# A factorization-machine kernel: the left rows and 12 chunks of x by an int32 load of the sync engine beside GpSimd's converting loads

## The chip, the cores and the metric

The kernel runs on one core of a Trainium2 chip. The metric is device time in microseconds, the median of several executions; before the change it is 129.65 us. "Before" is the kernel without the change.

## The reference

```python
# r_x0: (1024, 12500) int32, values 0 or 1;  L0_rec_W: (12500, 16) float32
m = (x0 > 0).astype(W.dtype)
s = m @ W
q = m @ jnp.sum(W * W, axis=-1)
return 0.5 * (jnp.sum(s * s, axis=-1) - q)        # (1024,)
```

## The kernel before

The host lays x out transposed: 12500 fields go over 128 partitions as 97 chunks of 128 fields, each 1024 batch columns wide, and 84 fields are left over. These left rows are packed as 64 and 32 rows into `LEFT` = 768 columns. So x_dram is an int32 tensor of 128 rows, with 768 + 97 x 1024 columns; a chunk is 512 KB of int32. W is 99 blocks of 16 f32 columns.

Five engines run their own streams of instructions, tied by semaphores.

The sync engine (SP) issues the load of W (L106), then waits for the result and stores it (L108).

GpSimd (POOL) issues every load of x. They convert: int32 in HBM, bf16 in SBUF. The first brings the left rows and 14 chunks into `x_first` (L121); five more loads of 14 chunks (`HALF`) go in turn to the two halves of the buffer (L127), each issued once the masks of the load two before it are made, which is when its half is free. Blocks of 6 and 2 chunks follow (L117), and the tail (L136): the last 5 chunks, cut by groups of batch tiles (4, 2, 1, 1 tiles), so that the end can be closed tile by tile. The halves are named `x_first` and `x_half` in the profile.

VectorE (DVE) first turns W into `wq_parts` (L148 to L167): W and half the negated sum of its squares, each as three bf16 parts, 51 columns a chunk. Then it makes the masks (x > 0, bf16), all by one helper (L170): the left rows, then pairs of chunks (128 x 2048) into a ring of two slots, then the tail. `mask_ready` counts pair masks, and `mask_used` counts what TensorE is done with; a slot is written again only then. Last come the sums over the parts, the squares and the final sum (L201 to L227).

TensorE (PE) multiplies (L232): the mask of one batch tile (128 x 128) is the stationary operand and the 51 weight columns move, 8 products a chunk, 16 a pair, all into 8 PSUM banks, one for each batch tile. 792 products in all.

The order of service between the sync engine's queue and GpSimd's is left to the DMA engines.

Of the kernel before, what the change touches and what calls it, by code (L numbers as in the profile page):

```python
# [10 lines left out]
BF16 = mybir.dt.bfloat16  # L11
I32 = mybir.dt.int32

P = 128
BATCH = 1024
# [9 lines left out]
MAIN = CHUNKS - TAIL  # L25
LEFT_ROWS = (64, 32)
LEFT = sum(BATCH * rows // P for rows in LEFT_ROWS)
ALL_CHUNKS = CHUNKS + len(LEFT_ROWS)

HALF = 14
TURNS = 3
BLOCKS = [(0, 0, 6), (0, 6, 2)]

PAIR = 2
RING = 2
HALF_PAIRS = HALF // PAIR
PAIRS = MAIN // PAIR

# [4 lines left out]
def build(nc: bass.Bass, x: bass.AP, W: bass.AP, out: bass.AP):  # L45

    FACTORS = W.shape[2]
    COLS = FACTORS + 1
    assert MAIN == 2 * TURNS * HALF + sum(k for _, _, k in BLOCKS) and PAIRS % RING == 0

    with ExitStack() as ctx:  # L51
        def sb(name, shape, dt):
            return ctx.enter_context(nc.sbuf_tensor(name, shape, dt))

        def sem(name):
            return ctx.enter_context(nc.semaphore(name))

        x_first = sb("x_first", [P, LEFT + HALF * BATCH], BF16)
        x_left = x_first[:, 0:LEFT]
        x_half = [x_first[:, LEFT:LEFT + HALF * BATCH], sb("x_half1", [P, HALF * BATCH], BF16)]  # L60
        masks = sb("masks", [P, RING, PAIR * BATCH], BF16)
        x_tail = sb("x_tail", [P, TAIL * BATCH], BF16)
        mask_tail = sb("mask_tail", [P, TAIL * BATCH], BF16)
        mask_left = sb("mask_left", [P, LEFT], BF16)
# [10 lines left out]
        acc = ctx.enter_context(nc.psum_tensor("acc", [P, TILES, 512], F32))  # L75

        w_loaded = sem("w_loaded")
        half_loaded = [sem(f"half_loaded{h}") for h in range(2)]
        block_loaded = [sem(f"block_loaded{n}") for n in range(len(BLOCKS))]
        group_loaded = [sem(f"group_loaded{g}") for g in range(len(TILE_GROUPS))]  # L80
        prep_done = sem("prep_done")
        left_ready = sem("left_ready")
        mask_ready = sem("mask_ready")

        mask_used = sem("mask_used")
# [6 lines left out]
        CLOSE_STEPS = 6  # L92

        def block_start(n):
            return 2 * TURNS * HALF + sum(k for _, _, k in BLOCKS[:n])

        def group_place(g):

# [5 lines left out]
        @block.sync  # L104
        def _(sp):
            sp.dma_start(w[:, :, :], W).then_inc(w_loaded, 16)  # L106
            sp.wait_ge(close_done, CLOSE_STEPS)
            sp.dma_start(out, y[:, :]).then_inc(out_stored, 16)  # L108
            sp.wait_ge(out_stored, 16)

        @block.gpsimd
        def _(pool):

            def load_block(n):
                h, c, k = BLOCKS[n]
                at = LEFT + block_start(n) * BATCH
                pool.dma_start(x_half[h][:, c * BATCH:(c + k) * BATCH],  # L117
                             x[:, at:at + k * BATCH]).then_inc(block_loaded[n], 16)

            at = LEFT + HALF * BATCH  # L120
            pool.dma_start(x_first[:, :], x[:, 0:at]).then_inc(half_loaded[0], 16)  # L121
            for b in range(1, 2 * TURNS):
                if b >= 2:

                    pool.wait_ge(mask_ready, (b - 1) * HALF_PAIRS)
                at = LEFT + b * HALF * BATCH
                pool.dma_start(x_half[b % 2][:, :], x[:, at:at + HALF * BATCH]).then_inc(half_loaded[b % 2], 16)  # L127


            pool.wait_ge(mask_ready, (2 * TURNS - 1) * HALF_PAIRS)  # L130
            for n in range(len(BLOCKS)):
                load_block(n)
            for g in range(len(TILE_GROUPS)):
                a, size = group_place(g)
                at = LEFT + MAIN * BATCH + a
                pool.dma_start(x_tail[:, a:a + size], x[:, at:at + size]).then_inc(group_loaded[g], 16)  # L136

        @block.vector
        def _(dve):

            def w_part(t):
                return wq_parts[:, :, t, 0:FACTORS]

            def q_part(t):
                return wq_parts[:, :, t, FACTORS]

            dve.wait_ge(w_loaded, 16)
            nc.vector.tensor_copy(w_part(0), w[:, :, :]).then_inc(prep_done, 1)  # L148
            nc.vector.tensor_tensor(w_sq[:, :, :], w[:, :, :], w[:, :, :], ALU.mult).then_inc(prep_done, 1)  # L149
            dve.wait_ge(prep_done, 1)  # L150
            nc.vector.tensor_tensor(w_rest[:, :, :], w[:, :, :], w_part(0), ALU.subtract).then_inc(prep_done, 1)  # L151
            dve.wait_ge(prep_done, 3)
            nc.vector.tensor_copy(w_part(1), w_rest[:, :, :]).then_inc(prep_done, 1)  # L153
            dve.wait_ge(prep_done, 4)
            nc.vector.tensor_tensor(w_part(2), w_rest[:, :, :], w_part(1), ALU.subtract).then_inc(prep_done, 1)  # L155

            nc.vector.tensor_reduce(q[:, :], w_sq[:, :, :], AX_X, ALU.add).then_inc(prep_done, 1)  # L157
            dve.wait_ge(prep_done, 6)
            nc.vector.tensor_scalar(q_half[:, :], q[:, :], -0.5, None, ALU.mult).then_inc(prep_done, 1)
            dve.wait_ge(prep_done, 7)  # L160
            nc.vector.tensor_copy(q_part(0), q_half[:, :]).then_inc(prep_done, 1)
            dve.wait_ge(prep_done, 8)
            nc.vector.tensor_tensor(q_rest[:, :], q_half[:, :], q_part(0), ALU.subtract).then_inc(prep_done, 1)
            dve.wait_ge(prep_done, 9)
            nc.vector.tensor_copy(q_part(1), q_rest[:, :]).then_inc(prep_done, 1)
            dve.wait_ge(prep_done, 10)
            nc.vector.tensor_tensor(q_part(2), q_rest[:, :], q_part(1), ALU.subtract).then_inc(prep_done, 1)  # L167

            def make_mask(dst, src):
                return nc.vector.tensor_scalar(dst, src, 0.0, None, ALU.is_gt)  # L170

            def pair_mask(slot, h, c):
                src = x_half[h][:, c * BATCH:(c + PAIR) * BATCH]
                make_mask(masks[:, slot, :], src).then_inc(mask_ready, 1)

            dve.wait_ge(half_loaded[0], 16)
            make_mask(mask_left[:, :], x_left).then_inc(left_ready, 1)

            with dve.Fori(0, TURNS, 1) as turn:
                for h in range(2):  # L180
                    dve.wait_ge(half_loaded[h], (turn + 1) * 16)
                    for n in range(HALF_PAIRS):
                        k = h * HALF_PAIRS + n

                        dve.wait_ge(mask_used, turn * (2 * HALF_PAIRS) + (k + 1))  # L185
                        pair_mask(k % RING, h, n * PAIR)

            for b, (h, c, count) in enumerate(BLOCKS):
                dve.wait_ge(block_loaded[b], 16)
                for n in range(count // PAIR):  # L190
                    k = block_start(b) // PAIR + n
                    dve.wait_ge(mask_used, k + 1)
                    pair_mask(k % RING, h, c + n * PAIR)

            def tail_mask(g):
                a, size = group_place(g)
                dve.wait_ge(group_loaded[g], 16)
                make_mask(mask_tail[:, a:a + size], x_tail[:, a:a + size]).then_inc(tail_ready, 1)

            def add_parts(j, k):  # L200
                return nc.vector.tensor_reduce(  # L201
                    sums[:, j:j + k, :],
                    acc[:, j:j + k, 0:PARTS * COLS].rearrange("p j (t f) -> p j f t", t=PARTS),
                    AX_X, ALU.add)

            def half_square(j, k):
                half = sums[:, j:j + k, 0:FACTORS]
                return nc.vector.scalar_tensor_tensor(out=half, in0=half, scalar=0.5, in1=half, op0=ALU.mult,  # L208
                                                      op1=ALU.mult)


            tail_mask(0)
            tail_mask(1)
            dve.wait_ge(acc_done, 1)
            add_parts(0, 4).then_inc(close_done, 1)
            tail_mask(2)
            dve.wait_ge(close_done, 1)
            half_square(0, 4).then_inc(close_done, 1)
            tail_mask(3)
            dve.wait_ge(acc_done, 2)  # L220
            add_parts(4, 3).then_inc(close_done, 1)
            dve.wait_ge(acc_done, 3)
            add_parts(7, 1).then_inc(close_done, 1)
            dve.wait_ge(close_done, 4)
            half_square(4, 4).then_inc(close_done, 1)
            dve.wait_ge(close_done, 5)
            nc.vector.tensor_reduce(y[:, :], sums[:, :, :], AX_X, ALU.add).then_inc(close_done, 1)  # L227
# [82 lines left out]
```

## Time and profile before

| | |
|---|---|
| median of 3 runs | 129.65 us (128.84 to 129.71) |
| profiled execution | 129.94 us, its span 128.2 us |
| TensorE products | 38.2 us busy, 792 |
| VectorE | 47.5 us busy, 68 |
| GpSimd | 6.7 us busy, 16 |
| DMA queue 0 (GpSimd's loads) | 25.63 MB written as bf16 |
| DMA queue 1 (sync engine's) | 0.82 MB |
| read from HBM | 52.06 MB |

The span runs from the first to the last instruction; the execution's own time is 1.7 us longer. Bytes in the DMA tables are bytes as written, so a converting load reads twice as many. A DMA share of 1.00 means that all 16 engines of the core are busy; by the way their packets are recorded it can be a little above.

### The profile page before, as it was taken

The page shows a single profiled execution, that of the slowest core. Times are in us where ns is not written, and L with a number is a line of the kernel's source. Part 1 is how long each engine was busy: PE and PEld are TensorE (multiplying, and loading weights), DVE is VectorE, ACT ScalarE, POOL GpSimd, SP SyncE. Part 2 cuts the span into 40 slices and gives each one's busy share as a digit, 9 for nine tenths or more (in the row PEclk, how much of TensorE's full clock was granted, in tenths as well). Part 3 has the DMA queues.
Part 4 walks back from the last instruction along what each step waited for, and adds up shares of the span by engine and source line. Part 5 has one row for each costly group of instructions (what it writes and reads, how often), then busy time and mean ns, then how long its engine had stood idle before and what let it go on. Part 6 is the DMA issues. An engine that isn't in the chain of part 4 may idle for free.

```text
span 128.2 us, 1934 instructions
## 1 busy us (share of the span) xinstructions
PE 38.2 (30%) x792; PEld 33.9 (26%) x792; DVE 47.5 (37%) x68; POOL 6.7 (5%) x16
## 2 busy tenths in 40 slices
PE   0000000187000880005920039500097000795361
PEld 0000000186000870005810038400086000684350
DVE  0499940275001750007700048200374000866263
POOL 4000000001000010000010000100003600000000
PEclk9999999999755569555595555775556955559555
DMA  4997979897979796969797979797979798999940
GB/s 134 298 264 160 292 151 259 179 268 161 268 161 277 152 286 143 286 143 286 152 277 152 277 152 277 152 277 152 277 161 268 161 268 178 196 203 220 199 78 4
DMA packets 2017, 26.45 MB, mean 206 GB/s; under 512 B 352, under 2 KB 608, under 8 KB 1120
## 3 DMA queue, kind: packets, MB, share of 16 engines
q0 software_dynamic: 1728, 25.63, 94.1%
q1 hardware_dynamic: 288, 0.82, 2.0%
q14 instruction: 1, 0.01, 0.0%
HBM read 52.06 MB, written 0.00 MB: 406 GB/s over the span
## 4 chain that ended last, share of the span: by engine, by line
DMA 79%; DVE 8%; PE 7%; issue 3%; POOL 2%; DVEq 0%; ACTq 0%
DMA x_first<-x_dram 60%; DMA x_tail<-x_dram 19%; PE acc L232 7%; DVE masks L170 7%; POOL x_tail L136 1%; POOL x_first L117 1%; DVE mask_left L170 0%; DVE mask_tail L170 0%; DVE y L227 0%; DVE sums L208 0%; DVE sums L201 0%; DVEq L185 0%; ACTq L51 0%
## 5 line engine op out<-in xcount | busy, mean ns | idle before, releaser
L232 PE MATMUL acc<-wq_parts,masks 128*128 x736 | 35.2, 216 | 59.8 <-DVE masks L170 58.6
L232 PEld LDWEIGHTS acc<-wq_parts,masks 128*128 128x128 bf16 x736 | 31.6, 117 | 63.4 <-issue 63.2
L170 DVE TENSOR_SCALAR masks<-x_half 128x2048 bf16<-128x2048 bf16 x21 | 14.3, 692 | 35.6 <-DMA x_half<-x_dram 32.1
L170 DVE TENSOR_SCALAR masks<-x_first 128x2048 bf16<-128x2048 bf16 x25 | 17.0, 692 | 27.8 <-DMA x_first<-x_dram 23.5
L232 PE MATMUL acc<-wq_parts,mask_left 64*128 64x51 bf16 (+1 forms) x16 | 0.6, 217 | 24.7 <-DVE mask_left L170 24.7
L232 PEld LDWEIGHTS acc<-wq_parts,mask_left 64*128 64x128 bf16 (+1 forms) x16 | 0.4, 109 | 24.7 <-issue 24.6
L148 DVE CAST wq_parts<-w 128x1584 bf16<-128x1584 f32 x1 | 1.8, 1802 | 4.9 <-DMA w<-W_dram 4.9
L127 POOL DMA_DIRECT2D x_first<-x_dram x2 | 1.1, 530 | 45.3 <-DVE masks L170 45.3
L232 PE MATMUL acc<-wq_parts,mask_tail 128*128 128x51 bf16 x40 | 2.5, 222 | 2.8 <-DVE mask_tail L170 2.8
L127 POOL DMA_DIRECT2D x_half<-x_dram x3 | 1.6, 534 | 32.0 <-DVE masks L170 32.0
L170 DVE TENSOR_SCALAR mask_tail<-x_tail 128x640 bf16<-128x640 bf16 (+2 forms) x4 | 2.0, 493 | 3.4 <-DMA x_tail<-x_dram 3.4
L232 PEld LDWEIGHTS acc<-wq_parts,mask_tail 128*128 128x128 bf16 x40 | 1.9, 119 | 3.4 <-DVE mask_tail L170 3.4
L170 DVE TENSOR_SCALAR mask_left<-x_first 128x768 bf16<-128x768 bf16 x1 | 0.4, 361 | 6.5 <-DMA x_first<-x_dram 6.5
L136 POOL DMA_DIRECT2D x_tail<-x_dram x4 | 2.1, 563 | 0.0
L117 POOL DMA_DIRECT2D x_first<-x_dram x2 | 1.1, 531 | 16.4 <-DVE masks L170 16.4
L155 DVE TENSOR_TENSOR wq_parts<-w_rest,wq_parts 128x1584 bf16<-128x1584 f32 x1 | 1.8, 1809 | 0.0
L153 DVE CAST wq_parts<-w_rest 128x1584 bf16<-128x1584 f32 x1 | 1.8, 1805 | 0.0
L149 DVE TENSOR_TENSOR w_sq<-w 128x1584 f32<-128x1584 f32 x1 | 1.8, 1800 | 0.0
L151 DVE TENSOR_TENSOR w_rest<-w,wq_parts 128x1584 f32<-128x1584 f32 x1 | 1.8, 1800 | 0.0
L157 DVE TENSOR_REDUCE q<-w_sq 128x99 f32<-128x1584 f32 x1 | 1.8, 1796 | 0.0
L201 DVE TENSOR_REDUCE sums<-acc 128x68 f32<-128x204 f32 (+2 forms) x3 | 0.9, 297 | 0.3 <-PE acc L232 0.3
L121 POOL DMA_DIRECT2D x_first<-x_dram x1 | 0.7, 667 | 0.8 <-ACTq L51 0.8
(11 smaller groups left out, 3.1 us busy)
## 6 DMA issues: line engine op xcount, KB each, us to landing
x_half<-x_dram POOLq DMA_DIRECT2D x3, 3584.0 KB, 27.5
x_first<-x_dram POOLq DMA_DIRECT2D x2, 3584.0 KB, 27.0
x_first<-x_dram POOLq DMA_DIRECT2D x1, 3776.0 KB, 22.9
x_first<-x_dram POOLq DMA_DIRECT2D x1, 1536.0 KB, 17.8
w<-W_dram SPq DMA_DIRECT2D x1, 792.0 KB, 4.2
x_tail<-x_dram POOLq DMA_DIRECT2D x1, 640.0 KB, 22.3
x_first<-x_dram POOLq DMA_DIRECT2D x1, 512.0 KB, 19.8
x_tail<-x_dram POOLq DMA_DIRECT2D x1, 320.0 KB, 23.3
```

The lines of the kernel that those rows point to most:

```text
L117: pool.dma_start(x_half[h][:, c * BATCH:(c + k) * BATCH], x[:, at:at + k * BATCH]).then_inc(block_loaded[n], 16)
L127: pool.dma_start(x_half[b % 2][:, :], x[:, at:at + HALF * BATCH]).then_inc(half_loaded[b % 2], 16)
L136: pool.dma_start(x_tail[:, a:a + size], x[:, at:at + size]).then_inc(group_loaded[g], 16)
L148: nc.vector.tensor_copy(w_part(0), w[:, :, :]).then_inc(prep_done, 1)
L149: nc.vector.tensor_tensor(w_sq[:, :, :], w[:, :, :], w[:, :, :], ALU.mult).then_inc(prep_done, 1)
L151: nc.vector.tensor_tensor(w_rest[:, :, :], w[:, :, :], w_part(0), ALU.subtract).then_inc(prep_done, 1)
L153: nc.vector.tensor_copy(w_part(1), w_rest[:, :, :]).then_inc(prep_done, 1)
L155: nc.vector.tensor_tensor(w_part(2), w_rest[:, :, :], w_part(1), ALU.subtract).then_inc(prep_done, 1)
L157: nc.vector.tensor_reduce(q[:, :], w_sq[:, :, :], AX_X, ALU.add).then_inc(prep_done, 1)
L170: return nc.vector.tensor_scalar(dst, src, 0.0, None, ALU.is_gt)
L201: return nc.vector.tensor_reduce(sums[:, j:j + k, :], acc[:, j:j + k, 0:PARTS * COLS].rearrange("p j (t f) -> p j f t", t=PARTS), AX_X, AL ...
L232: return nc.tensor.matmul(acc[:, j, 0:PARTS * COLS], mask, weights, start=start, stop=stop, skip_group_check=True)
```

## The change

The sync engine issues, right behind W, one plain int32 load of the left rows and 12 chunks into a buffer of its own, `x_plain`. GpSimd starts with its converting loads of 14 chunks: four of them in the loop, then a block of 14, then blocks of 6 and 4, then the tail as before. VectorE makes the masks of the left rows and of 6 pairs straight from int32, before those of GpSimd's first load. All counts of masks that GpSimd's and VectorE's waits use move by 6, and GpSimd waits once more, between the block of 14 and the last two.

```diff
+PLAIN_LOADS = [12]
+PLAIN = sum(PLAIN_LOADS)
 HALF = 14
-TURNS = 3
-BLOCKS = [(0, 0, 6), (0, 6, 2)]
+TURNS = 2
+BLOCKS = [(0, 0, HALF), (1, 0, 6), (1, 6, 4)]
...
-        x_first = sb("x_first", [P, LEFT + HALF * BATCH], BF16)
-        x_left = x_first[:, 0:LEFT]
-        x_half = [x_first[:, LEFT:LEFT + HALF * BATCH], sb("x_half1", [P, HALF * BATCH], BF16)]
+        x_plain = sb("x_plain", [P, LEFT + PLAIN * BATCH], I32)
+        x_half = [sb(f"x_half{h}", [P, HALF * BATCH], BF16) for h in range(2)]
...
             sp.dma_start(w[:, :, :], W).then_inc(w_loaded, 16)
+            a, end = 0, LEFT
+            for n, k in enumerate(PLAIN_LOADS):
+                end += k * BATCH
+                sp.dma_start(x_plain[:, a:end], x[:, a:end]).then_inc(plain_loaded[n], 16)
+                a = end
...
-            at = LEFT + HALF * BATCH
-            pool.dma_start(x_first[:, :], x[:, 0:at]).then_inc(half_loaded[0], 16)
-            for b in range(1, 2 * TURNS):
+            for b in range(2 * TURNS):
                 if b >= 2:
-                    pool.wait_ge(mask_ready, (b - 1) * HALF_PAIRS)
-                at = LEFT + b * HALF * BATCH
+                    pool.wait_ge(mask_ready, PLAIN_PAIRS + (b - 1) * HALF_PAIRS)
+                at = LEFT + (PLAIN + b * HALF) * BATCH
                 pool.dma_start(x_half[b % 2][:, :], x[:, at:at + HALF * BATCH]).then_inc(half_loaded[b % 2], 16)
-            pool.wait_ge(mask_ready, (2 * TURNS - 1) * HALF_PAIRS)
-            for n in range(len(BLOCKS)):
-                load_block(n)
+            pool.wait_ge(mask_ready, PLAIN_PAIRS + (2 * TURNS - 1) * HALF_PAIRS)
+            load_block(0)
+            pool.wait_ge(mask_ready, PLAIN_PAIRS + 2 * TURNS * HALF_PAIRS)
+            load_block(1)
+            load_block(2)
...
-            dve.wait_ge(half_loaded[0], 16)
-            make_mask(mask_left[:, :], x_left).then_inc(left_ready, 1)
+            dve.wait_ge(plain_loaded[0], 16)
+            make_mask(mask_left[:, :], x_plain[:, 0:LEFT]).then_inc(left_ready, 1)
+
+            k = 0
+            for n, count in enumerate(PLAIN_LOADS):
+                dve.wait_ge(plain_loaded[n], 16)
+                for _ in range(count // PAIR):
+                    a = LEFT + k * PAIR * BATCH
+                    dve.wait_ge(mask_used, k + 1)
+                    make_mask(masks[:, k % RING, :], x_plain[:, a:a + PAIR * BATCH]).then_inc(mask_ready, 1)
+                    k += 1
```

## Rows read from the trace of the kernel before

**Rows 1.** The page: busy time, DMA in 40 slices, HBM bytes.
```profile
PE 38.2 (30%) x792; PEld 33.9 (26%) x792; DVE 47.5 (37%) x68; POOL 6.7 (5%) x16
...
DMA  4997979897979796969797979797979798999940
...
HBM read 52.06 MB, written 0.00 MB: 406 GB/s over the span
```

**Rows 2.** The chain of waits: start us, us, what.
```profile
1.23 22.91 DMA x_first<-x_dram
...
100.76 23.93 DMA x_tail<-x_dram
...
124.72 0.34 DVE mask_tail L170
```

**Rows 3.** Timeline of the first 32 us: start us, us, engine, line, operation.
```profile
0.74 0.38 SPq L106 DMA_DIRECT2D w<-W_dram  x1
1.23 0.67 POOL L121 DMA_DIRECT2D x_first<-x_dram  x1 [0.79 <-ACTq L51]
1.89 0.55 POOL L127 DMA_DIRECT2D x_half<-x_dram  x1
...
17.07 0.61 DVE L167 TENSOR_TENSOR wq_parts<-q_rest,wq_parts 128x99 bf16<-128x99 f32 x1
24.16 0.36 DVE L170 TENSOR_SCALAR mask_left<-x_first 128x768 bf16<-128x768 bf16 x1 [6.48 <-DMA x_first<-x_dram]
...
25.07 1.29 DVE L170 TENSOR_SCALAR masks<-x_first 128x2048 bf16<-128x2048 bf16 x2 [0.55 <-PE acc L232]
```

**Rows 4.** Timeline, the second load's masks and the last loads.
```profile
41.16 1.29 DVE L170 TENSOR_SCALAR masks<-x_half 128x2048 bf16<-128x2048 bf16 x2 [10.13 <-DMA x_half<-x_dram]
...
47.41 0.53 POOL L127 DMA_DIRECT2D x_half<-x_dram  x1 [15.56 <-DVE masks L170]
...
108.82 1.29 DVE L170 TENSOR_SCALAR masks<-x_half 128x2048 bf16<-128x2048 bf16 x2 [10.95 <-DMA x_half<-x_dram]
...
118.50 0.69 DVE L170 TENSOR_SCALAR masks<-x_first 128x2048 bf16<-128x2048 bf16 x1 [0.34 <-DMA x_first<-x_dram]
...
119.35 0.87 PE L232 MATMUL acc<-wq_parts,masks 128*128 x16 [0.46 <-DVE masks L170]
121.54 0.83 DVE L170 TENSOR_SCALAR mask_tail<-x_tail 128x2560 bf16<-128x2560 bf16 x1 [2.35 <-DMA x_tail<-x_dram]
```

**Rows 5.** Windows: stretch, length, busy by engine, clock, DMA share, GB/s.
```profile
1.20:1.60 0.40, 0.00 (x0) 0.00 (x0) 0.00 (x0) 0.37 (x1) 1.00 0.00 0
1.60:2.80 1.20, 0.00 (x0) 0.00 (x0) 0.00 (x0) 0.83 (x2) 1.00 0.92 227
2.80:4.00 1.20, 0.00 (x0) 0.00 (x0) 0.00 (x0) 0.00 (x0) 1.00 1.10 426
24.20:41.10 16.90, 5.62 (x128) 4.95 (x128) 5.08 (x8) 0.53 (x1) 0.78 1.01 217
```

**Rows 6.** DMA from 1.6 to 3.8 us: 40 slices of 0.055 us, packets, queues.
```profile
GB/s 0 0 461 346 230 461 230 0 230 0 0 115 230 230 0 461 230 461 230 576 230 346 115 576 346 115 576 461 346 230 691 346 461 346 691 230 576 115 230 806
DMA packets 107, 0.68 MB, mean 308 GB/s; under 512 B 0, under 2 KB 0, under 8 KB 107
...
q1 hardware_dynamic: 107, 0.68, 95.4%
```

**Rows 7.** Groups of instructions on VectorE, by shape: busy us, mean ns.
```profile
L170 DVE TENSOR_SCALAR masks<-x_half 128x2048 bf16<-128x2048 bf16 x21 | 14.3, 692 | 35.6 <-DMA x_half<-x_dram 32.1 <-PE acc L232 3.3
...
L148 DVE CAST wq_parts<-w 128x1584 bf16<-128x1584 f32 x1 | 1.8, 1802 | 4.9 <-DMA w<-W_dram 4.9
...
L159 DVE TENSOR_SCALAR q_half<-q 128x99 f32<-128x99 f32 x1 | 0.2, 211 | 0.0
```

**Rows 8.** DMA packets of 21.95:22.75 and 23.6:24.2 us; under 512 B are completions.
```profile
DMA packets 30, 0.43 MB, mean 538 GB/s; under 512 B 15, under 2 KB 15, under 8 KB 15
...
DMA packets 5, 0.11 MB, mean 191 GB/s; under 512 B 1, under 2 KB 1, under 8 KB 1
```

More of the change, by code:

```diff
@@ L28 @@
 ALL_CHUNKS = CHUNKS + len(LEFT_ROWS)
+PLAIN_LOADS = [12]
+PLAIN = sum(PLAIN_LOADS)
 HALF = 14
-TURNS = 3
-BLOCKS = [(0, 0, 6), (0, 6, 2)]
+TURNS = 2
+BLOCKS = [(0, 0, HALF), (1, 0, 6), (1, 6, 4)]
 PAIR = 2
 RING = 2
+PLAIN_PAIRS = PLAIN // PAIR
 HALF_PAIRS = HALF // PAIR
@@ L48, in build @@
     COLS = FACTORS + 1
-    assert MAIN == 2 * TURNS * HALF + sum(k for _, _, k in BLOCKS) and PAIRS % RING == 0
+    assert MAIN == PLAIN + 2 * TURNS * HALF + sum(k for _, _, k in BLOCKS) and PAIRS % RING == 0
     with ExitStack() as ctx:
@@ L77, in build @@
         w_loaded = sem("w_loaded")
+        plain_loaded = [sem(f"plain_loaded{n}") for n in range(len(PLAIN_LOADS))]
         half_loaded = [sem(f"half_loaded{h}") for h in range(2)]
@@ L94, in block_start @@
         def block_start(n):
-            return 2 * TURNS * HALF + sum(k for _, _, k in BLOCKS[:n])
+            return PLAIN + 2 * TURNS * HALF + sum(k for _, _, k in BLOCKS[:n])
         def group_place(g):
@@ L183, in _ @@
                         k = h * HALF_PAIRS + n
-                        dve.wait_ge(mask_used, turn * (2 * HALF_PAIRS) + (k + 1))
-                        pair_mask(k % RING, h, n * PAIR)
+                        dve.wait_ge(mask_used, turn * (2 * HALF_PAIRS) + (PLAIN_PAIRS + k + 1))
+                        pair_mask((PLAIN_PAIRS + k) % RING, h, n * PAIR)
             for b, (h, c, count) in enumerate(BLOCKS):
```

## The prediction, made before the change ran

> **What bounds the kernel now.** I read the page first: TensorE is busy for 38.2 us and VectorE for 47.5 us of a span of 128.2 us, while the DMA line stands at 9 or 7 tenths from the second slice to the end, and 52.06 MB are read from HBM [rows 1]. Then the chain of waits: from 1.23 us to 124.7 us it is transfers, with short stretches of masks and products between them, and behind the last transfer only some 3.5 us of closing work, the store among it [rows 2]. These masks stand in the chain only because a load is issued behind them. The stretch between two landings settles whether that issue matters. The first load of 14 chunks and the left rows lands at 24.14 us, the next one at 41.16 us, the sixth at 108.82 us [rows 2, 3, 4]. Five loads of 14 chunks in 84.7 us are 16.9 us each, or 1.209 us a chunk (512 KB of int32 read, so 434 GB/s). In such an interval the DMA share is 1.01 [rows 5]: a load is issued 6.25 us behind the landing before it (41.16 to 47.41) [rows 4], and another one of 16.9 us is then in flight. The kernel is bound by one stream of bytes that never runs dry. Counted back from 24.14 us by 14.75 chunks, the stream of x has its effective start at 6.3 us; counted forward, 6.3 + 97.75 x 1.209 = 124.5 us, against 124.7 seen. What the change does is decided by three questions: does it change the price of a byte, does it fill time at the front, and does the stream stay unbroken.
>
> **Price of a byte: 0.** The bytes read are the same: 12 chunks and the left rows go over another queue. What changes is that 12.75 chunks are written as 4 bytes and not as 2. The nearest row is W, also 4 bytes to 4 bytes from the sync engine: once under way, 2.8 to 4.0 us, it moves 426 GB/s read and written [rows 5]. A converting load moves 217 GB/s of bf16, twice as much read, 434 GB/s. By the first the 6.68 MB take 15.7 us, by the second 15.4. The dear end is W as a whole: 0.81 MB in the 3.2 us from 1.71 to 4.9 us, its slow beginning with it, 3.95 us a MB, so 26.4 us, 11 us more. I take 15.4, as the slow beginning is paid once and is paid by W already. The cheap end is below nothing by little: no row shows more than 434 GB/s for long.
>
> **The front: 0.** W's packets begin at 1.71 us, and until 3.8 us all 107 packets are of the sync queue, at 95.4% of the engines [rows 5, 6]. GpSimd has issued its two loads at 1.23 and 1.89 us already [rows 3], so "at once" is as before. The DMA share is 0.92 and then 1.10 up to 4.0 us [rows 5], and W lands at 4.9 us [rows 7]; between that and the effective start of x at 6.3 us lies mostly the lag of one engine (below). So a plain load behind W finds hardly any idle time to fill. W is still issued first. VectorE's preparation of the weights ends at 17.7 us [rows 3], before any load of x can land.
>
> **The masks of plain data.** A bf16 mask costs 0.36 us for 768 elements and 0.692 us for 2048 [rows 3, 7]: 0.259 ns an element and some 0.16 us fixed. From int32 there is no row. The two nearest disagree: TENSOR_SCALAR from f32 to f32, 99 elements, 211 ns, less 0.16 is 0.515 ns an element; the CAST from f32 to bf16, 1584 elements, 1802 ns, is 1.037 [rows 7]. By the first a pair mask is 0.16 + 2048 x 0.515 = 1.215 us, by the second 2.28 us; six of them 7.3 or 13.7 us in place of six at VectorE's and TensorE's common pace of 0.88 (two in 1.76). I take the first: it is the same operation and has one simple run on each side, while the cast writes pieces of 16 into rows of 51. The left mask comes to 0.56 us in place of 0.36 (0.96 by the cast). Beside the stream these costs are free as long as the next load is issued in time.
> The Trainium skill, VectorE: DVE Perf Modes, Mode 2×_2P, has one-source operations with source and destination in SBUF make two results a cycle whatever the element size; by it the pair mask is about 1.22 us, an estimate, so the same sum as by the TENSOR_SCALAR row, while the cast row would give the third rival below. The trace agrees for f32 to f32; no row shows int32.
>
> **The stream's one weak place.** Load 2 of the converting loads (0, 1, 2, ...) is now issued behind 13 masks (6 plain, 7 of load 0), not 7, and VectorE takes the plain ones first. Queued in front of it are W, plain, load 0 and load 1: 40.75 chunks, so the stream runs dry at 6.3 + 40.75 x 1.209 = 55.6 us in any order of service. When do 13 masks end?
> If the engines serve plain right behind W, it lands at 21.7 us, its masks end near 30 us, load 0 lands at 38.6 us and load 2 is issued at 44.9 us: 10 us to spare.
> If they share between the queues, by rows or by whole loads, both have landed only at 6.3 + 26.75 x 1.209 = 38.6 us. Then 0.93 us from the left rows' landing to the first pair mask (24.14 to 25.07 [rows 3]) plus 0.2 for the slower left mask, 7.3 for six masks, 6.25 for load 0 up to the issue: 53.3 us. From issue to first packet no row is clean for GpSimd. The sync engine's W takes 0.97 us (0.74 to 1.71 [rows 3, 6]); GpSimd's issue at 1.23 has its first packet only after 3.8 us, but behind W, so I take 2.7 us as the long end. That is 54.3 to 56.0 us against 55.6 us: a delay of 0 to 0.4 us. I take 0.1.
> So all orders but one give nearly the same end. There is some slack hidden in this: of the 16 completions of the first load 15 fall in 21.95 to 22.75 us and the last one in 23.6 to 24.2 us [rows 8]. One engine runs some 1.3 us behind the rest, and it sets every landing. A short dry spell costs the 15 others their lead and the time of the kernel nothing.
>
> **The other edits: 0.** Four loads of 14 chunks, then blocks of 14, 6 and 4: the GpSimd queue gets one wait more. Behind it stand two blocks and four tails; they are issued from 6.3 us after load 3's landing (some 89.4 us) on, so at 95.7 us, and the block of 14 ahead of them feeds the stream until 106.3 us. The six issues take 3.2 us there as before. The last block before the tail has 4 chunks, not 2: two pair masks from 118.5 us, the second pair's products done near 121.1 us, by the pace of the rows (0.87 us a pair, [rows 4]), against a tail that lands at 121.5 us: hidden by 0.4 us. The sync engine's wait for the result stands behind one more issue of 0.4 us, at 1.2 us. Closing work is untouched.
>
> **Sum.** The profiled execution took 129.94 us for a span of 128.2, 0.3 above the median of 129.65; the three runs spread by 0.87. Profiled: 129.94 + 0 + 0 + 0.1 = 130.0; on the scale of the median 129.7 us.
>
> **Rivals.**
> *The lagging engine catches up.* Its lag is there with the first load of GpSimd and constant afterwards, so it may come from that load's beginning. With a plain load to work on meanwhile it could vanish: 1.3 us less at the end, 128.4 us. Against it: its cause is in no view, and in the shared order a dry spell takes up to 0.4 us back.
> *Plain is served last.* If an engine drains what lies in GpSimd's queue, both loads, before it turns to plain, plain lands at 55.6 us and the stream is then empty. Masks from there: 55.6 + 1.13 + 7.3 + 6.25 = 70.3 us, first packet 71.3 to 73.0, so 15.7 to 17.4 us of dry stream: 146.3 us. It decides once plain lands later than some 40 us. For it: both loads are issued by 2.4 us [rows 3]. Against it: W's 107 packets were not held up by those loads, and plain is issued before W ends.
> The Trainium skill, DMA: Bandwidth & Descriptors, Queues, rings and completion order, says that an engine takes a whole packet of typically 9 to 17 descriptors from one queue before it turns to the next. With two loads inside such a packet this is what would happen; with one load, the shared order above. The trace agrees so far that no packet of x stands among W's.
> *Masks at the cast's price, in the shared order.* 0.4 + 6.4 us later, load 2 is issued at 60.1 us, first packet at 61.1 to 62.8: 5.5 to 7.2 us dry, 136.1 us. In the order with plain first it costs nothing.
> *Plain bytes dearer than converted ones*, somewhere up to the 11 us above: 131 to 135 us. W's rate once under way speaks against it.
>
> **How the numbers follow.** Unchanged end, 129.0 to 130.6 us: 0.57. Lag gone, 128.1 to 128.9: 0.17. Plain last, 146.3: 0.11. Cast's price and shared order, 136.1: 0.09. Dearer bytes: 0.06. One per cent is 1.3 us, about what a measurement of this kernel can tell from no change: faster is below 128.35, which is some half of the second case; slower is above 130.95, the last three. The range from 128.3 to 136.3 leaves out the plain-last case and the lower part of the second.
>
> **What would show it.** DMA share of 1.0 up to 55 us, and either plain landing near 21.7 us or both near 38.6 us; pair masks from int32 of 1.2 us; the issue of load 2 at 45 or 53 us; later loads at intervals of 16.9 us; last tail landing near 124.7 us. I am wrong if a hole of several us stands near 55 us, if plain's landing is alone and late, or if the intervals themselves change.

## The result: 1.8% slower

131.68 us (130.66 to 132.46, 6 runs) against 129.37 us for the kernel before (6 runs, the three of its table among them): a ratio of 1.018, interval 1.013 to 1.023. The profiled execution took 131.48 us with a span of 129.7 us, 1.54 us more than the profiled one of before. The range (128.3 to 136.3) holds it; the forecast itself, no change at 129.7 us, missed it by 2 us.

The page of the changed kernel: VectorE and the DMA line, the two queues, and what was read.

```profile
PE 38.9 (30%) x792; PEld 34.1 (26%) x792; DVE 50.3 (39%) x68; POOL 6.2 (5%) x15
...
DMA  4989799898999999899798989999997969999940
...
q0 software_dynamic: 1584, 22.28, 81.4%
q1 hardware_dynamic: 432, 7.50, 14.1%
...
HBM read 52.06 MB, written 0.00 MB: 401 GB/s over the span
```

The bytes are those of [rows 1], at 401 GB/s in place of 406: time was lost, and no traffic was added. The timeline shows where (start us, us, engine, line, operation). Load 0, 1, 2, 3 are GpSimd's loads of 14 chunks in the order of their issue; a load has landed when the last of the 16 DMA engines has finished its share:

```profile
1.17 0.42 SPq L114 DMA_DIRECT2D x_plain<-x_dram  x1
1.22 1.21 POOL L133 DMA_DIRECT2D x_half<-x_dram  x2 [0.78 <-ACTq L55]
...
37.76 0.56 DVE L178 TENSOR_SCALAR mask_left<-x_plain 128x768 bf16<-128x768 int32 x1 [19.69 <-DMA x_plain<-x_dram]
...
38.95 6.94 DVE L178 TENSOR_SCALAR masks<-x_plain 128x2048 bf16<-128x2048 int32 x6 [0.63 <-PE acc L249]
...
45.81 0.70 DVE L178 TENSOR_SCALAR masks<-x_half 128x2048 bf16<-128x2048 bf16 x1
...
52.05 0.53 POOL L133 DMA_DIRECT2D x_half<-x_dram  x1 [49.62 <-DVE masks L178]
...
54.75 1.30 DVE L178 TENSOR_SCALAR masks<-x_half 128x2048 bf16<-128x2048 bf16 x2 [3.00 <-DMA x_half<-x_dram]
...
74.11 1.30 DVE L178 TENSOR_SCALAR masks<-x_half 128x2048 bf16<-128x2048 bf16 x2 [13.40 <-DMA x_half<-x_dram]
...
91.02 1.30 DVE L178 TENSOR_SCALAR masks<-x_half 128x2048 bf16<-128x2048 bf16 x2 [10.95 <-DMA x_half<-x_dram]
...
107.88 1.29 DVE L178 TENSOR_SCALAR masks<-x_half 128x2048 bf16<-128x2048 bf16 x2 [10.90 <-DMA x_half<-x_dram]
```

Read the landings: VectorE starts on a load's first masks within 0.1 us of it. Load 1 is there at 54.7 us, 0.9 us before the 55.6 us that the stream of before makes of the same bytes. Load 2 follows after 19.4 us, 2.5 us more than the 16.9 of [rows 4, 5]. Loads 3 and the block of 14 come 16.9 us apart again. So there is a gain of 0.9 us in the first 55 us and one loss of 2.5 us, at the load that GpSimd issued at 52.05 us. Together they make the 1.5 us between the two profiles.

How the two queues were served shows in two short stretches, 6.1 to 8.24 and 8.24 to 10.1 us (packets of all queues, then by queue):

```profile
DMA packets 16, 0.46 MB, mean 214 GB/s; under 512 B 0, under 2 KB 0, under 8 KB 0
...
q0 software_dynamic: 16, 0.46, 100.1%
...
DMA packets 16, 0.84 MB, mean 449 GB/s; under 512 B 0, under 2 KB 0, under 8 KB 0
...
q1 hardware_dynamic: 16, 0.84, 104.4%
```

Sixteen packets of GpSimd's load come first, one for each engine, then sixteen of the plain one. The engines alternate row by row, and both loads land together.

Four stretches of the DMA engines around the start and the landing of load 2, in this order: 53.5 to 54.4 us, 54.8 to 55.6, 71.3 to 72.3, 72.6 to 73.7. A packet under 512 B is an engine's completion, its report that its share of a load is done; the others are rows:

```profile
DMA packets 27, 0.32 MB, mean 351 GB/s; under 512 B 16, under 2 KB 16, under 8 KB 16
...
DMA packets 5, 0.14 MB, mean 179 GB/s; under 512 B 0, under 2 KB 0, under 8 KB 0
...
q0 software_dynamic: 5, 0.14, 112.9%
...
DMA packets 23, 0.34 MB, mean 344 GB/s; under 512 B 11, under 2 KB 11, under 8 KB 11
...
DMA packets 12, 0.20 MB, mean 182 GB/s; under 512 B 5, under 2 KB 5, under 8 KB 5
```

All 16 engines complete load 1 within 0.9 us, where [rows 8] had one straggler; that lag is gone. Of the 27 packets of that stretch 16 are completions and 11 are first rows of load 2. The five other engines get their first row only between 54.8 and 55.6 us, 2.7 to 3.6 us behind the issue, and these rows are slow as well: 112.9% of 16 engines' time in 0.8 us is 2.9 us for each of the five, where a row of a running stream takes 2.14 us (100.1% of 2.14 us, above). At the end of load 2 it is again eleven, between 71.3 and 72.3 us, and five, between 72.6 and 73.7 us. So there is a lag again, of more engines and larger, and no later load makes it up: the landings stay 16.9 us apart.

### The profile page after: what moved, and what is told of

Read it like the earlier page. It is cut to its first block, busy times and chain, and to the rows that moved or that the text cites. A ratio compares the mean times of both kernels' runs of the same rounds, so it can differ in the third digit from the quotient of the medians.

```text
span 129.7 us, 1919 instructions
## 1 busy us (share of the span) xinstructions
PE 38.9 (30%) x792; PEld 34.1 (26%) x792; DVE 50.3 (39%) x68; POOL 6.2 (5%) x15
## 4 chain that ended last, share of the span: by engine, by line
DMA 72%; PE 10%; DVE 9%; issue 2%; another core or an unknown queue 2%; POOL 2%; SPq 0%; DVEq 0%
DMA x_plain<-x_dram 28%; DMA x_half<-x_dram 23%; DMA x_tail<-x_dram 20%; PE acc L249 10%; DVE masks L178 8%; POOL x_tail L144 1%; POOL x_half L125 1%; DVE mask_left L178 0%; SPq L110 0%; DVE mask_tail L178 0%; DVE y L244 0%; DVE sums L225 0%; DVE sums L218 0%; DVEq L202 0%
## 5 line engine op out<-in xcount | busy, mean ns | idle before, releaser
L249 PE MATMUL acc<-wq_parts,masks 128*128 x736 | 35.9, 216 | 47.5 <-DVE masks L178 46.3
L178 DVE TENSOR_SCALAR masks<-x_half 128x2048 bf16<-128x2048 bf16 x40 | 27.0, 693 | 48.5 <-DMA x_half<-x_dram 42.3
L178 DVE TENSOR_SCALAR mask_left<-x_plain 128x768 bf16<-128x768 int32 x1 | 0.6, 559 | 19.7 <-DMA x_plain<-x_dram 19.7
L178 DVE TENSOR_SCALAR masks<-x_plain 128x2048 bf16<-128x2048 int32 x6 | 6.9, 1224 | 0.6 <-PE acc L249 0.6
L133 POOL DMA_DIRECT2D x_half<-x_dram x4 | 2.3, 568 | 58.8 <-DVE masks L178 58.0
L125 POOL DMA_DIRECT2D x_half<-x_dram x3 | 1.6, 531 | 35.2 <-DVE masks L178 35.2
L175 DVE TENSOR_TENSOR wq_parts<-q_rest,wq_parts 128x99 bf16<-128x99 f32 x1 | 0.6, 605 | 0.0
```

Source lines behind the costliest of these rows:

```text
L125: pool.dma_start(x_half[h][:, c * BATCH:(c + k) * BATCH], x[:, at:at + k * BATCH]).then_inc(block_loaded[n], 16)
L249: return nc.tensor.matmul(acc[:, j, 0:PARTS * COLS], mask, weights, start=start, stop=stop, skip_group_check=True)
```

## Experiments

The first four ran on one chip with 29 runs of the kernel before beside them (129.74 us, 128.63 to 130.55); the last four on another chip with 19 (129.61 us, 128.76 to 130.44).

**1. The masks of load 0 first.** VectorE takes load 0's seven pairs before the plain ones, so load 2 waits for 7 masks; the host lays the columns out to match.

```diff
-                    pool.wait_ge(mask_ready, PLAIN_PAIRS + (b - 1) * HALF_PAIRS)
+                    pool.wait_ge(mask_ready, (PLAIN_PAIRS if b > 2 else 0) + (b - 1) * HALF_PAIRS)
...
+            dve.wait_ge(half_loaded[0], 16)
+            for n in range(HALF_PAIRS):
+                dve.wait_ge(mask_used, n + 1)
+                pair_mask(n % RING, 0, n * PAIR)
...
+    order = list(range(HALF, HALF + PLAIN)) + list(range(0, HALF)) + list(range(HALF + PLAIN, MAIN))
```

> The changed kernel, with the masks of load 0 made before those of the plain chunks (the columns are laid out so that the sums stay the same), so that load 2 waits for 7 masks and not 13. Theory (the dry start): the changed kernel is slower because load 2 is issued at 52.05 us, 1.5 us before its queue runs empty, and a load that starts on an empty queue reaches its last engines late and slowly. Issued at 37.5 + 1.3 + 6.3 = 45 us it should start without a break, all loads behind it should land 16.9 us apart, the engines should stay within 0.9 us of each other, and the end should be 1.0 us or more before that of the kernel before: 128.0 to 128.5 us. Rival (plain bytes, the second queue or the blocks of 14, 6 and 4 cost the time): it stays at 131 to 132 us.

129.09 us (128.98 to 129.23), ratio 0.997 (0.993 to 1.001) to the kernel before, where the changed kernel has 1.018. Its timeline, load 2's issue and the landings of loads 1, 2 and 3:

```profile
44.59 0.96 POOL L133 DMA_DIRECT2D x_half<-x_dram  x1 [42.16 <-DVE masks L178]
54.19 1.29 DVE L178 TENSOR_SCALAR masks<-x_half 128x2048 bf16<-128x2048 bf16 x2 [3.04 <-DMA x_half<-x_dram]
...
71.14 1.29 DVE L178 TENSOR_SCALAR masks<-x_half 128x2048 bf16<-128x2048 bf16 x2 [11.01 <-DMA x_half<-x_dram]
...
88.11 1.29 DVE L178 TENSOR_SCALAR masks<-x_half 128x2048 bf16<-128x2048 bf16 x2 [11.01 <-DMA x_half<-x_dram]
```

Issued at 44.6 us, load 2 lands 16.95 us behind load 1, and the 2.5 us are gone. The rival is out as the cause of the 2 us. The size was expected too well (128.0 to 128.5). The kernel before itself ranges over 1.9 us here, so its lag is probably not in every run; and the shortest run of this kernel is 0.35 us above the shortest of before (128.98 against 128.63). The trace shows a place for that: of the 16 completions of the last block before the tail, the one of 4 chunks, 15 fall between 116.4 and 117.0 us and one between 117.1 and 117.6.

```profile
DMA packets 37, 0.12 MB, mean 193 GB/s; under 512 B 15, under 2 KB 15, under 8 KB 36
...
DMA packets 20, 0.10 MB, mean 195 GB/s; under 512 B 1, under 2 KB 1, under 8 KB 20
```

In experiment 4, which keeps the blocks of 6 and 2, all 16 fall between 116.4 and 117.0 us. So the other blocks may cost some 0.3 us; no run changes them alone.

**2. The kernel before, load 2 issued late.** It waits for 14 masks and not 7.

```diff
-                    pool.wait_ge(mask_ready, (b - 1) * HALF_PAIRS)
+                    pool.wait_ge(mask_ready, (b - 1) * HALF_PAIRS + (HALF_PAIRS if b == 2 else 0))
```

> The kernel before, with load 2 issued only when the masks of load 1 are made too (about 47.4 us in place of 31.3 us), so that the stream is dry for certain from about 40 us. It shows issue to first packet of a GpSimd load on an idle queue, engine by engine. Theory (the dry start is dear): first engines get packets 1.5 us behind the issue, the last ones 3.5 us, first rows take up to 3.3 us in place of 2.13, the spread of the completions of load 2 is over 2 us, the execution takes 129.5 + (47.4 + 3.5 + 1 - 40.7) = about 140.5 us. Rival (the prediction's picture: 1 us to the first packet, no new lag): 129.5 + (48.4 - 40.7) = 137.2 us with the spread unchanged.

139.38 us in one run, span 137.6 us. The issue at 47.37 us in the timeline and the landing; then the packets from 41.0 to 48.5 us, from 48.5 to 49.2, and the completions of load 1 (39.1 to 39.7) and of load 2 (66.2 to 67.1):

```profile
47.37 0.53 POOL L127 DMA_DIRECT2D x_first<-x_dram  x1 [44.94 <-DVE masks L170]
...
67.47 1.29 DVE L170 TENSOR_SCALAR masks<-x_first 128x2048 bf16<-128x2048 bf16 x2 [20.39 <-DMA x_first<-x_dram]
```

```profile
DMA packets 0, 0.00 MB, mean 0 GB/s; under 512 B 0, under 2 KB 0, under 8 KB 0
...
DMA packets 16, 0.46 MB, mean 655 GB/s; under 512 B 0, under 2 KB 0, under 8 KB 0
...
q0 software_dynamic: 16, 0.46, 431.2%
...
DMA packets 15, 0.00 MB, mean 0 GB/s; under 512 B 15, under 2 KB 15, under 8 KB 15
...
DMA packets 32, 0.46 MB, mean 510 GB/s; under 512 B 16, under 2 KB 16, under 8 KB 16
```

On an idle queue all 16 engines have their first row 1.1 to 1.8 us behind the issue, and the load lands 20.1 us behind it, 3.2 more than the 16.9 of a running stream. That is the whole price of a restart. The first rows are slow as well as late: 431.2% of 16 engines' time in 0.7 us is 3.0 us a row in place of 2.14. My theory was wrong in one point: no engine is 3.5 us late here, and the completions of load 2 lie within 0.9 us, not over 2. The 139.38 us lie between its 140.5 and the rival's 137.2. The one engine that lags at load 1 in this run (its completion is not among the 15) has caught up at load 2: an idle queue restarts evenly, and the wait for it takes an old lag away.

**3. Four plain chunks in place of 12.**

```diff
-PLAIN_LOADS = [12]
+PLAIN_LOADS = [4]
-TURNS = 2
-BLOCKS = [(0, 0, HALF), (1, 0, 6), (1, 6, 4)]
+TURNS = 3
+BLOCKS = [(0, 0, 2), (0, 2, 2)]
```

The added wait between the last blocks goes too.

> The changed kernel with 4 plain chunks in place of 12, three turns of two loads of 14, then blocks of 2 and 2. Load 2 then waits for 9 masks, and is issued near 38 us against a queue that runs empty near 44 us. Theory (dry start): no break, and the lag of one engine that the kernel before shows from its first load is gone too, as a plain load is served while GpSimd's first load is being set up: 128.0 to 128.6 us. Rival (a plain load costs time by itself, by its bytes or its slower masks): between the kernel before and the changed one by its share, 130.2 us. Rival (the lag has nothing to do with it): 129.4 us, as before.

129.23 us (128.72 to 130.0), ratio 0.997 (0.992 to 1.001). In its profiled execution (129.22 us) load 2 is issued at 35.4 us and the loads land 16.9 us apart. No cost of plain bytes shows. By the median, whether it is better than before stays unclear. The spans say more: 11 of its 12 are 126.9 to 127.2 us, where the 29 of before go from 126.8 to 128.6, so the long spans of before are nearly gone here, and what makes some runs longer lies outside the span.

**4. Only the left rows plain.**

```diff
+            sp.dma_start(x_left[:, :], x[:, 0:LEFT]).then_inc(left_loaded, 16)
...
-            dve.wait_ge(half_loaded[0], 16)
-            make_mask(mask_left[:, :], x_left).then_inc(left_ready, 1)
+            dve.wait_ge(left_loaded, 16)
+            make_mask(mask_left[:, :], x_left[:, :]).then_inc(left_ready, 1)
```

> The kernel before with the left rows alone (768 columns) as a plain int32 load of the sync engine behind W; GpSimd's loads are those of the kernel before without them. The smallest part of the change. Theory (time in front hides the start of GpSimd's first load): 0.9 us of plain work more in front of it, the first load's packets start near 5.1 us and not 4.2, and the lag of 1.3 us of one engine is smaller or gone: 128.3 to 129.0 us. Rival (lag not tied to the start): 129.4 us, spread of 1.3 us unchanged.

128.87 us (128.65 to 129.29), ratio 0.9945 (0.991 to 0.998): the best of all, and the steadiest beside the first, while the kernel before ranges from 128.63 to 130.55 on the same chip. The completions of its first load, 21.9 to 22.65 us:

```profile
DMA packets 32, 0.46 MB, mean 612 GB/s; under 512 B 16, under 2 KB 16, under 8 KB 16
```

All 16 lie within 0.75 us; in [rows 8] one comes over 0.8 us behind the other 15. So the lag is gone with 0.9 us of plain work behind W. But the edit does two things: it also takes the left rows out of GpSimd's first load, as the change and the experiments 1 and 3 do. Which of the two ends the lag is not shown. The shortest run is no shorter than that of before; the long ones are gone.

**5 to 8. When load 2 is issued, and the changed kernel again.** The kernel of the first experiment, with only the number of masks that load 2 waits for changed (7 there; here 13, 12, 11). The edit for 13 is shown; those for 12 and 11 have 5 and 4 in place of the 6:

```diff
-                    pool.wait_ge(mask_ready, (PLAIN_PAIRS if b > 2 else 0) + (b - 1) * HALF_PAIRS)
+                    pool.wait_ge(mask_ready, (PLAIN_PAIRS if b > 2 else 6) + (b - 1) * HALF_PAIRS)
```

> The first experiment (masks of load 0 first) with one number changed: load 2 waits for 13 masks, as in the changed kernel, so it is issued near 51.4 us in place of 44.6 us, against a stream that runs dry at 53.3 us. Order, work and bytes are those of the first experiment. Theory (the late issue alone is the cost): between issue and full speed lie 2.1 to 2.7 us, so this is 0.5 us or more late and meets engines that fall idle: 130 to 131.7 us, load 2 lands over 17.3 us behind load 1, the engines spread by over 1 us. Rival (the order of the masks, or the layout of the columns, made the difference): 129.1 us as in the first experiment.

> The same with 12 masks: load 2 issued near 50.3 us, 3.0 us before the stream runs dry. Theory (a restart needs 2.1 to 2.7 us): just in time, 129.1 to 129.6 us, spread of the engines under 1 us. Rival (the set-up needs up to 3.5 us, as the last engines of the changed kernel show it): 129.6 to 130.5 us, with some engines late.

> The same with 11 masks: load 2 issued near 49.1 us, 4.2 us before the stream runs dry. Both theories of the threshold: 129.1 us as in the first experiment. If the plain masks on VectorE beside the issue were what hurts, it would be slower here too.

> The changed kernel itself, on the same chip and in the same rounds as the three waits, for a fair ratio. 131.7 us, 2.0% over the variant with 11 masks; load 2 issued near 52 us, its landing 19 us or more behind that of load 1, engines spread by over 1.5 us from there on. Rival (the first profile was a chance): engines within 1 us and under 130.5 us.

| kernel | load 2 issued | lands behind load 1 | median, us | ratio to before |
|---|---|---|---|---|
| 7 masks (experiment 1) | 44.59 | 16.95 | 129.09 | 0.997 (0.993 to 1.001) |
| 11 masks | 49.64 | 16.92 | 129.43 | 1.001 (0.998 to 1.004) |
| 12 masks | 51.06 | 18.79 | 129.53 (129.24 to 131.77) | 0.998 (0.994 to 1.002) |
| 13 masks | 52.02 | 18.53 | 131.06 | 1.010 (1.004 to 1.016) |
| changed kernel | 51.82 | 19.28 | 131.69 | 1.019 (1.011 to 1.026) |

The median of experiment 1 is from the other chip. There are 10 runs with 11 masks, 11 with 12, and only four each with 13 (130.82 to 133.0) and of the changed kernel (131.19 to 133.0). The ratios with 12 and 13 masks leave out the longest runs, three and one of them; the means of all runs give 1.005 and 1.015.

With 13 masks the time (130 to 131.7) and the landing (over 17.3 us) came as expected, and the rival, the order of the masks or of the columns, is out. With 11 masks the landing came as expected, the time 0.3 us higher. The changed kernel repeated itself, 1.7% over 11 masks where 2.0% was expected. With 12 masks neither theory holds: of the 11 runs seven took 129.24 to 129.73 us, as if in time, and four took 130.91 or more, above the rival's 130.5.

The intervals between landings are from one profiled execution each; that of 12 masks is one of the long runs, 130.91 us. Its packets from 53.5 to 54.4 us and from 54.4 to 55.6, then around the completions of load 2, 70.6 to 71.3 and 72.9 to 73.3:

```profile
DMA packets 31, 0.43 MB, mean 478 GB/s; under 512 B 16, under 2 KB 16, under 8 KB 16
...
DMA packets 0, 0.00 MB, mean 0 GB/s; under 512 B 0, under 2 KB 0, under 8 KB 0
...
DMA packets 31, 0.46 MB, mean 655 GB/s; under 512 B 15, under 2 KB 15, under 8 KB 15
...
DMA packets 11, 0.29 MB, mean 717 GB/s; under 512 B 1, under 2 KB 1, under 8 KB 1
```

Load 2's issue in it, and in the kernel with 11 masks, and the two landings around each:

```profile
51.06 0.96 POOL L133 DMA_DIRECT2D x_half<-x_dram  x1 [48.64 <-DVE masks L178]
54.65 1.29 DVE L178 TENSOR_SCALAR masks<-x_half 128x2048 bf16<-128x2048 bf16 x2 [2.75 <-DMA x_half<-x_dram]
...
73.44 1.30 DVE L178 TENSOR_SCALAR masks<-x_half 128x2048 bf16<-128x2048 bf16 x2 [12.90 <-DMA x_half<-x_dram]
```

```profile
49.64 0.98 POOL L133 DMA_DIRECT2D x_half<-x_dram  x1 [47.21 <-DVE masks L178]
54.41 1.30 DVE L178 TENSOR_SCALAR masks<-x_half 128x2048 bf16<-128x2048 bf16 x2 [2.77 <-DMA x_half<-x_dram]
...
71.33 1.30 DVE L178 TENSOR_SCALAR masks<-x_half 128x2048 bf16<-128x2048 bf16 x2 [10.97 <-DMA x_half<-x_dram]
```

The work, its order and the bytes are the same: moving the issue alone, from 49.64 to 52.02 us, carries the kernel from 129.4 to 131.1 us on one chip. The edge lies between 3.9 us (free) and 2.5 us (some runs lose some 2 us) ahead of the first engine's running dry at some 53.5 us. With 12 masks 15 engines have their first row of load 2 by 54.4 us and go on as if nothing had been. The 16th has none by 55.6 us, 4.5 us behind the issue, and completes some 2 us late, which costs nearly as much as five late engines do: a load lands with its last engine. With 11 masks GpSimd's issue takes 0.98 us in place of 0.53, beside the int32 masks on VectorE; it costs nothing.

## Why the prediction missed, step by step

The range holds the result, but by luck: its upper part stood for masks at the cast's price and for dearer plain bytes, and neither came. The forecast of no change failed at the stream's weak place, below.

*The bound, one stream of bytes*: right. Every kernel here ends the sooner, the less its stream is broken.

*Price of a byte*: right. No experiment with 4 or 12 plain chunks and an early issue has a median clear of that of before on the slow side.

*The front, 0*: wrong by the size of the lag. No idle time is filled, as it said; but the lag of one engine went with the change, the rival with a chance of 0.17. It is worth 0.9 us at load 1's landing. It did not show at the end, as the late start of load 2 made a new one.

*The masks from int32*: right. The groups by shape of the changed kernel:

```profile
L178 DVE TENSOR_SCALAR masks<-x_plain 128x2048 bf16<-128x2048 int32 x6 | 6.9, 1224 | 0.6 <-PE acc L249 0.6
...
L178 DVE TENSOR_SCALAR mask_left<-x_plain 128x768 bf16<-128x768 int32 x1 | 0.6, 559 | 19.7 <-DMA x_plain<-x_dram 19.7
```

They took 1.224 us against 1.215 predicted, and 0.559 against 0.56; the six together took 6.94 us of the timeline against 7.3. What the Trainium skill says in VectorE: DVE Perf Modes, Mode 2×_2P, two results a cycle for one-source operations of any element size, the trace bears out for int32 to bf16: the prediction's estimate from that section was 1.22 us.

*The order of service*: it was the shared one, row by row, as the likeliest picture had it. Both loads were there by 37.8 us (38.6 predicted), and plain last is out. The Trainium skill's packets of typically 9 to 17 descriptors (DMA: Bandwidth & Descriptors, Queues, rings and completion order) would have held a queue's rows together, 8 of each load on an engine. Here each turn was one row, and the measurement decides.

*The other edits, 0*: nearly right. The blocks of 14, 6 and 4 may cost some 0.3 us (experiment 1).

*The stream's weak place*: the step that failed. It was found where it is, with the issue foreseen at 53.3 us and seen at 52.05. What failed is "a delay of 0 to 0.4 us. I take 0.1." and "A short dry spell costs the 15 others their lead and the time of the kernel nothing". The delay was 2.5 us. With the issue as seen, the prediction's own sum gives none at all: 52.05 + 2.7 = 54.75 us, before its 55.6. Three terms were mis-sized.

First, the moment at which the stream runs dry. The 55.6 us are the landing that the lagging engine sets, plus the short way from the last completion to the landing. Without the lag all 16 engines finish load 1 between 53.5 and 54.4 us, 1.2 to 2.1 us sooner, and the lead of 15 engines that was to pay for a dry spell no longer exists.

Second, I priced a restart by its first packet alone, 1.0 to 2.7 us. The first packet is within that, 1.1 to 1.8 us on an idle queue, but the load pays 3.2 us in all until it lands. By this price the load issued at 52.05 would have landed at 52.05 + 20.1 = 72.15 us, 0.6 us late.

Third, the other 2 us: it landed at 74.1 because five engines got their first rows later than those of an idle queue do, up to 3.6 us behind the issue and not 1.8, and took 2.9 us for each. No row of before priced this, and the prediction had no bound for it: it took all 16 engines to be served alike.

Why a few engines are served late when they run dry just then is open. It is not the distance to the issue alone: with 12 masks one engine is late though the issue is 2.5 us ahead, and on the idle queue none is. Nor is it VectorE beside the issue: with 11 masks int32 masks run beside it without harm, and in the changed kernel VectorE idles from 51.75 us on. The lag of the kernel before's first load may be of the same kind; this was not tested. Open too is the 0.6 us between 13 masks and the changed kernel, with four runs of each and intervals that overlap.

## What to carry to other kernels

In a kernel bound by its stream of loads, compute for each load when the queue ahead of it runs dry, by its first engine and not by the landing, and issue it well before: here 3.9 us ahead was free, 2.5 us cost some 2 us in four of 11 runs, and 1.5 to 1.8 us ahead cost 1.5 to 2 us by the medians. Data that come over a second queue do not shorten the stream, but their masks stand in front of the next buffer's release; take first the data whose buffer the next load needs. A load ends with its slowest engine, so look at the completions engine by engine and not at the mean DMA share, which hardly moved here.

## What the runs showed of the hardware

Two queues with rows of 56 KB and 51 KB read were served in strict alternation, one row of each a turn, in about 2.1 and 1.9 us, the lengths of the two stretches shown. So a plain int32 row and a converting row cost the same by bytes read. A GpSimd load on an idle queue has all its first rows under way 1.1 to 1.8 us behind the issue and lands 3.2 us later than in a running stream. Where the first engines ran out of rows 1.5 us behind the issue of such a load, five of the 16 got their first row 2.7 to 3.6 us behind it; where they ran out 2.5 us behind it, one still had none 4.5 us behind it. The landings behind stayed 16.9 us apart, so the lag stayed. An idle queue took a lag away.
